# Four-layer graph network: one windowed sum for each step's four items, and layer 2's gathered rows added in PSUM

### What is the reference?

```python
# layer 1
messages = relu(x @ W_msg.T + b_msg)
aggregated = segment_sum(messages[src], dst)
# layer 2: w1 and wg split by rows into parts for h[src], h[dst] and e (64 wide)
msg_in = concatenate([h[src], h[dst], e])
messages = (silu(msg_in @ w1 + b1) @ w2 + b2) * sigmoid(msg_in @ wg + bg)
agg = segment_sum(messages, dst) / maximum(deg, 1)
# layer 3: s, v are 32 + 96 columns of the nodes, w = silu(e8 @ fc1) @ fc2
mid_scal = concatenate([w0*se*es, w3*(ve . ev)/sqrt(3)])          # 64 wide
mid_vec  = concatenate([(w1*se) x ev, (w2*es) * ve])              # 192 wide
ns, nv = segment_sum(mid_scal, dst), segment_sum(mid_vec, dst)
```

### Which lines change?

The accumulators get three more blocks at their end, so that a window of four neighbouring blocks can always be addressed. A new row in SBUF, `slot_row`, holds each item's block minus the block of its quad's first item (0 to 3). TensorE writes an item's sum into that slot of a PSUM window of four blocks, adding to what is there, and VectorE adds the window to four accumulator blocks in one instruction. The window is zeroed first: in layer 1 by two matmuls with a zero operand, in layers 2 and 3 ScalarE writes zeros to slots 1 to 3 while the first item's matmul starts slot 0 anew. In layer 2 VectorE adds `G` to the products in PSUM in place, two halves of 512 columns, and then PSUM plus `E2` to `pre2`, again two halves; before, `E2` plus `G` was formed in SBUF one step earlier.

```diff
...
+ACCB = NBT + 3
+            def window(win, j, reg):
+
+                return win[:, 0, :] if j == 0 else at(win, pe.snap(reg, min_val=0, max_val=3))
...
@@ TensorE, edges1
+                    pe.load(slots, slot_row[0:1, bass.ds(item + (LEAD - 4), RING)])
...
-                            pe.wait_ge(ph["acc_done"], 4 * q - 8)
+                            pe.wait_ge(ph["acc_done"], q - 2)
                         pe.wait_ge(ph["oh_ready"], q)
+                        for lo in (0, 2):
+                            t.matmul(win1[o][:, lo:lo + 2, :], zeros_b[0:1, :],
+                                     ones_b[0:1, 0:1].unsqueeze(2).broadcast_to([1, 2, wid]), start=True, stop=True)
...
-                            mm = t.matmul(bank[2 * o + j // 2][:, j % 2 * wid:(j % 2 + 1) * wid], oh[:, (k - 1) % 4 * 4 + j, :],
-                                          at(G1, slot), start=True, stop=True)
+                            mm = t.matmul(window(win1[o], j, slots[k % 4 * 4 + j]), oh[:, (k - 1) % 4 * 4 + j, :],
+                                          at(G1, slot), start=False, stop=True, skip_group_check=True)
...
@@ TensorE, edges2 (edges3 alike, with win3)
+                    pe.load(slots, slot_row[0:1, bass.ds(item + (LEAD - 24), RING)])
...
-                        if item(8):
-                            pe.wait_ge(ph["acc_done"], 4 * q - 28)
+                        pe.wait_ge(zero_done, q - 5)
                         pe.wait_ge(ph["msg_done"], q - 5)
                         for j in range(4):
-                            mm = t.matmul(bank[6 + (k - 6) % 2][:, j * P:(j + 1) * P], oh2(k - 6)[:, j, :],
-                                          msg2[:, (k - 6) % 3, j, :], start=True, stop=True)
+                            mm = t.matmul(window(win2[(k - 6) % 2], j, slots[k % 4 * 4 + j]), oh2(k - 6)[:, j, :],
+                                          msg2[:, (k - 6) % 3, j, :], start=(j == 0), stop=True, skip_group_check=True)
...
@@ ScalarE, edges2: between the copy of silT2 and SiLU
+                        if item(8):
+                            act.wait_ge(ph["acc_done"], q - 7)
+                        a.activation(win2[(k - 6) % 2][:, 1:4, :], nothing(3, P), ACT.Copy).then_inc(zero_done, 1)
...
@@ ScalarE, edges3: first of a step
+                        if item(6):
+                            act.wait_ge(ph["acc_done"], q - 5)
+                        a.activation(win3[k % 2][:, 1:4, :], nothing(3, L3W), ACT.Copy).then_inc(zero_done, 1)
...
@@ VectorE
-            def add_item(layer, reg, ps, before):
+            def add_window(layer, reg, win, landed_quads, before):
...
-                v.tensor_tensor(to, ps, to, ALU.add).then_inc(EDGE[layer]["acc_done"], 1)
+                v.tensor_tensor(to, win, to, ALU.add).then_inc(EDGE[layer]["acc_done"], 1)
...
@@ VectorE, edges2
                         dve.wait_ge(ph["pre_done"], q - 1)
-                        dve.wait_ge(ph["eg_done"], q - 1)
+                        dve.wait_ge(quad_in[(k - 2) % AHEAD], QUAD_BEFORE[2][(k - 2) % AHEAD] + landed(64, AHEAD, q, k, 2))
+                        pre_of = lambda j: pre_bank(2 * k - 4 + j)[:, :].rearrange("p (a f) -> p a f", f=256)
+                        for j in range(2):
+                            at_rows = (k - 2) % 4 * 4 + 2 * j
+                            v.tensor_tensor(pre_of(j), pre_of(j), G[:, at_rows:at_rows + 2, :], ALU.add).then_inc(ph["eg_done"], 1)
+                        dve.wait_ge(e_back[(k - 2) % 2], landed(64, 2, q, k, 2))
...
-                            v.tensor_tensor(pre2[:, (k - 2) % 2, 2 * j:2 * j + 2, :],
-                                            pre_bank(2 * k - 4 + j)[:, :].rearrange("p (a f) -> p a f", f=256),
+                            dve.wait_ge(ph["eg_done"], 2 * q - 3 + j)
+                            v.tensor_tensor(pre2[:, (k - 2) % 2, 2 * j:2 * j + 2, :], pre_of(j),
                                             E2[:, (k - 2) % 2, 2 * j:2 * j + 2, :], ALU.add).then_inc(ph["add_done"], 1)
                     if item(7):
-                        dve.wait_ge(ph["agg_done"], q - 6)
-                        add(0)
+                        add_window(2, regs[k % 4 * 4], win2[(k - 7) % 2], q - 6, q - 7 if item(8) else None)
...
-                    if item(1):
-                        dve.wait_ge(e_back[(k - 1) % 2], landed(64, 2, q, k, 1))
-                        dve.wait_ge(quad_in[(k - 1) % AHEAD], QUAD_BEFORE[2][(k - 1) % AHEAD] + landed(64, AHEAD, q, k, 1))
-                        to = E2[:, (k - 1) % 2, :, :].rearrange("p j f -> p (j f)")
-                        v.tensor_tensor(to, to, G[:, (k - 1) % 4 * 4:(k - 1) % 4 * 4 + 4, :].rearrange("p j f -> p (j f)"),
-                                        ALU.add).then_inc(ph["eg_done"], 1)
...
@@ VectorE, edges3: one call ahead of the wait for w_done; add(0) to add(3) before
-                        dve.wait_ge(ph["agg_done"], q - 4)
-                        add(0)
+                        add_window(3, regs[k % 4 * 4], win3[(k - 1) % 2], q - 4, q - 5 if item(6) else None)
...
```

More of the change, by code:

```diff
@@ L50 @@
 L3W = 256
-BIGW = NBT * 512
+ACCB = NBT + 3
+BIGW = NBT * 512 + 3 * 128
 QUADS = ITEMS // 4
@@ L56 @@
 AHEAD = 8
-KEEP = (NBT * (D + L3W) - RING3 * L3W) // D
+KEEP = (NBT * D + (NBT - 3) * L3W - RING3 * L3W) // D
 KEEP2, BACK2 = 6, (6, 16, 32, NBT)
@@ L95, in gnn_layers @@
         acc = [big[:, 0:NBT * 128].rearrange("p (b f) -> p b f", f=128),
[L96 to L99, removed]
+               big[:, 0:ACCB * 129].rearrange("p (b f) -> p b f", f=129),
+               big[:, 0:ACCB * 128].rearrange("p (b f) -> p b f", f=128),
+               big[:, (NBT - 3) * L3W:2 * NBT * L3W].rearrange("p (b f) -> p b f", f=L3W)]
+        Qp = big[:, ACCB * 128:ACCB * 128 + NBT * 384].bitcast(BF16).rearrange("p (b f) -> p b f", f=768)
         src_it = sb("src_it", [P, META], I32)
         rel_it = sb("rel_it", [P, META])
-        blk_row = sb("blk_row", [1, LEAD + META], I32)
-        row_row = sb("row_row", [1, LEAD + META], I32)
+        item_rows = sb("item_rows", [P, LEAD + META], I32)
+        blk_row, row_row, slot_row = item_rows[0:1, :], item_rows[32:33, :], item_rows[64:65, :]
         G = sb("G", [P, RING, 256])
@@ L108, in gnn_layers @@
         ident, ones, iota = sb("ident", [P, P]), sb("ones", [P, P]), sb("iota", [P, P])
-        ones_b = sb("ones_b", [P, P], BF16)
+        ones_b, zeros_b, zero_1 = sb("ones_b", [P, P], BF16), sb("zeros_b", [1, P], BF16), sb("zero_1", [P, 1])
         tri, iota_p, icol = sb("tri", [P, P]), sb("iota_p", [P, 1]), sb("icol", [P, CHUNKS])
@@ L162, in gnn_layers @@
         a64, eT1, E1 = view(3072, [16, 64]), view(512, [2, 2, P]), view(1024, [2, 4, 256])
-        msg3 = x_and_big[:, KEEP * D:NBT * (D + L3W)].rearrange("p (r f) -> p r f", f=L3W)
+        msg3 = x_and_big[:, KEEP * D:NBT * D + (NBT - 3) * L3W].rearrange("p (r f) -> p r f", f=L3W)
         fc_both = view(4096, [512])
@@ L171, in gnn_layers @@
         src_row = view(6144, [META]).bitcast(I32)
-        G1 = big[:, NBT * 129:NBT * 129 + RING1 * 129].rearrange("p (r f) -> p r f", f=129)
+        G1 = big[:, ACCB * 129:ACCB * 129 + RING1 * 129].rearrange("p (r f) -> p r f", f=129)
         m_row = big[:, 8 * META:9 * META].bitcast(I32)
@@ L213, in gnn_layers @@
         bank = [psum[:, i * 512:(i + 1) * 512] for i in range(8)]
+        win1 = [psum[:, i * 1024:(i + 1) * 1024].rearrange("p (s f) -> p s f", f=256)[:, :, 0:129] for i in range(2)]
+        win2 = [bank[6 + i].rearrange("p (s f) -> p s f", f=P) for i in range(2)]
+        win3 = [psum[:, (4 + 2 * i) * 512:(6 + 2 * i) * 512].rearrange("p (s f) -> p s f", f=256) for i in range(2)]
         w3 = psum[:, 2 * 512 + 256:3 * 512 + 256].rearrange("p (j c f) -> p j c f", j=4, f=MUL)
@@ L238, in gnn_layers @@
         out_done = sem("out_done")
-        bins_out = sem("bins_out")
+        zero_done = sem("zero_done")
         def Phase(name, names):
@@ L599, in _ @@
             g.memset(ones_b[:], 1.0)
+            g.memset(zeros_b[:], 0.0)
+            g.memset(zero_1[:], 0.0)
             g.memset(cnt[:], 0.0)
             g.iota(edges_of[:], [[-2, P]], base=1, channel_multiplier=0, allow_small_or_imprecise_dtypes=True)
-            g.memset(blk_row[:], 0)
-            g.memset(row_row[:], 0)
+            g.memset(item_rows[:], 0)
             pool.drain().then_inc(const_ready, 1)
@@ L650, in _ @@
                 pool.wait_ge(blocks_out, 32)
-                pool.wait_ge(bins_out, 16)
+                pool.wait_ge(sort_bin, 16)
                 pool.wait_ge(small_copied, 96)
@@ L660, in tile @@
                             held(pool, sort_out[k], t * 48)
-                        held(pool, sort_bin, t * 16)
+                        held(pool, sort_bin, t * 16 + 16)
                     pool.dma_start(s_bb[:, 0:n], blk_f[sl, :].rearrange("e o -> o e").partition_broadcast(P)).then_inc(sort_in[0], 16)
@@ L756, in _ @@
                     if n % 4 == 0 and n >= 4 * quads:
```

(52 more changed lines are left out.)

14 lines of the change are left out of this document (removed).

### What did one profiled run look like?

One profiled execution on the slowest core, in us unless ns is written; L12 is line 12 of the kernel. 1 busy time (PEld: TensorE's weight loads), 2 busy tenths in 40 slices (PEclk: granted clock), 3 DMA queues, 4 the chain that ended last, 5 costly groups with the idle time before them and its releaser, 6 DMA issues. The chain is left out here.

```text
span 6142.7 us, 109574 instructions
## 1 busy us (share of the span) xinstructions
PE 4449.1 (72%) x21313; PEld 3390.7 (55%) x21314; DVE 3454.6 (56%) x11120; ACT 1900.8 (31%) x5384; POOL 3769.1 (61%) x3284
## 2 busy tenths in 40 slices
PE   3888888888635666666677877878785776678777
PEld 2666666666423444444556666666664554455556
DVE  6655555655462233333566666666664666666666
ACT  3322222222211222222233333333333443443443
POOL 2888888888716666666246656666543555555551
PEclk8555555555566767777788888888887777776678
DMA  5666665666544555555345555555442222222221
GB/s 166 98 90 90 92 92 90 90 90 90 71 109 131 156 154 157 156 158 158 115 133 151 153 150 152 158 152 152 146 130 75 42 43 43 42 43 43 42 43 44
DMA packets 937554, 658.88 MB, mean 107 GB/s; under 512 B 402828, under 2 KB 878955, under 8 KB 934290
## 3 DMA queue, kind: packets, MB, share of 16 engines
q0 software_dynamic: 212176, 281.46, 22.9%
q1 hardware_dynamic: 722294, 372.22, 22.5%
q10 hardware_dynamic: 2812, 2.00, 0.1%
HBM read 462.32 MB, written 224.57 MB: 112 GB/s over the span
## 5 line engine op out<-in xcount | busy, mean ns | idle before, releaser
L1497 DVE TENSOR_TENSOR x_and_big<-psum,x_and_big 128x129 f32 (+2 forms) x2496 | 825.2, 331 | 1208.2 <-remote 691.5
L727 POOL DMA_INDIRECT sums<-work,idx x832 | 1286.8, 1547 | 323.2 <-issue 174.6
L759 POOL DMA_INDIRECT G<-table,src_it x832 | 906.2, 1089 | 605.7 <-DVE work L1618 301.8
L759 POOL DMA_INDIRECT G<-table,work x782 | 758.1, 969 | 592.1 <-DVE work L1663 353.7
L759 POOL DMA_INDIRECT x_and_big<-table,work x782 | 753.3, 963 | 424.2 <-issue 214.6
L896 PE MATMUL psum<-work 128*128 128x128 f32 x1664 | 629.7, 481 | 191.7 <-DVE work L1544 112.5
L990 PE MATMUL psum<-x_and_big,oh 128*128 x1664 | 613.9, 534 | 99.2 <-ACT x_and_big L1198 54.4
L1144 ACT ACTIVATE work<-psum,work 128x128 f32<-128x128 f32 x832 | 305.8, 368 | 1068.4 <-PE psum L888 688.0
L896 PEld LDWEIGHTS psum<-work 128*128 128x128 f32 x1664 | 413.0, 308 | 380.1 <-DVE work L1544 252.7
L888 PE MATMUL psum<-x_and_big,work 128*128 x1664 | 590.0, 457 | 0.0
L990 PEld LDWEIGHTS psum<-x_and_big,oh 128*128 128x128 f32 x1664 | 434.4, 274 | 209.6 <-issue 129.4
(11 more groups left out here) (240 smaller groups left out, 7653.4 us busy)
## 6 DMA issues: line engine op xcount, KB each, us to landing
work<-e_pre SPq DMA_DIRECT2D x832, 128.0 KB
e_pre<-work SPq DMA_DIRECT2D x196, 512.0 KB
G<-e_meta SPq DMA_DIRECT2D x832, 64.0 KB
work<-e_a SPq DMA_DIRECT2D x195, 128.0 KB
e_a<-in_edge_attr_dram SPq DMA_DIRECT2D x51, 488.0 KB
sums<-work,idx POOLq DMA_INDIRECT x832
G<-table,src_it POOLq DMA_INDIRECT x832
sums<-x_and_big POOLq DMA_DIRECT2D x4, 3264.0 KB
```

The lines of the kernel that those rows point to most:

```text
L727: pool.indirect_dma_start(sums[k % COPIES], bass.IndirectOffsetOnAxis(ap=idx[:, k:k + 1], axis=0), z_out[:, k, :], None, compute_op=ALU.ad ...
L759: pool.indirect_dma_start(to, None, tab, bass.IndirectOffsetOnAxis(ap=of[:, n:n + 1], axis=0)).then_inc(quad_in[n // 4 % AHEAD], 16)
L1497: v.tensor_tensor(to, ps, to, ALU.add).then_inc(EDGE[layer]["acc_done"], 1)
```

### How long did it take before?

| | us |
|---|---|
| median of three runs | 6160.3 |
| profiled execution, its own time | 6144.33 |
| its span in the trace | 6142.7 |
| PE busy | 4449.1 (72%) |
| DVE busy | 3454.6 (56%) |
| ACT busy | 1900.8 (31%) |
| POOL busy | 3769.1 (61%) |
| mean granted TensorE clock | 0.706 |

### Faster or slower?

New time over old: 1.0113, so slower.

The changed kernel takes 6230.38 us (median of six runs, 6222.5 to 6236.72), the kernel before 6159.7 us beside it (six runs). The ratio is 1.0113, 95% interval 1.01 to 1.0126: the change costs 1.1%, some 70 us.

| | before | after |
|---|---|---|
| profiled execution's span, us | 6142.7 | 6222.7 |
| layer 1: first to last store of the edge rows, us | 1151.4 | 1167.2 |
| layer 2: first to last read of the edge rows, us | 1448.7 | 1552.1 |
| layer 3: first to last start of VectorE's 384-wide product, us | 1343.6 | 1309.4 |
| PE busy, us | 4449.1 | 4479.8 |

What follows compares the result with a forecast made beforehand. It took TensorE as layer 2's busier engine, layer 3 as waiting for VectorE's products, and layer 1 as not bound by the sums. Minus 60, minus 10 and plus 25 us gave 6115 us, range 6010 to 6240.

Steps and rivals of the forecast that it cites:

- VectorE's work, "0.45 us less in layer 3, 0.3 us less in layer 2": VectorE per quad: one sum for four saves 0.45 us in layers 3 and 2; layer 2's split addition costs 0.15 us more.
- Layer 3, "minus 60 us": Layer 3: of 0.45 us off VectorE some 0.3 us a quad counts, over 208 quads, minus 60 us.
- Layer 1 and the registers, "plus 25 us": Layer 1's two zeroing matmuls and TensorE's second set of registers: together plus 25 us.
- Layer 2, "0.3 us off, hidden for the most part behind TensorE, minus 10 us": Layer 2: VectorE does 0.3 us less, mostly hidden behind TensorE, the busier engine; minus 10 us.
- The strongest way to the other side, 6265 us: Layer 3's zeroing and layer 2's longer sum cost 0.25 us in each of 416 quads; slower by over 0.2%: chance 0.35.

### Why was the prediction wrong?

**The main cause.** The loss comes from layer 2's gathered rows being added in PSUM, between TensorE's products and everything that follows. With that part alone put back the kernel took 1.0013 times the time before instead of 1.0113, so about 62 us are its. Without the window's sum the same part costs twice that: 1.0178 with sums by item, against 0.9975 with layer 2 as before. The rest is the window: beside additions in SBUF it costs layer 2 0.38%, 23 us (0.9975 to 1.0013), and nothing once its sum stands behind the message product (0.997). Layers 1 and 3 gave back 15 us of these 85.

Before, VectorE added edge and gathered rows in SBUF (1.13 us from its start to the next) behind the message product, for the quad of the next step, when nothing waited for it; now two additions of 691 ns stand between the products and pre2, ahead of the message product. In the steps under 8 us (from one message product to the next) the time that this left empty became idle time: VectorE idles 1.08 us a step ahead of its first addition, where it idled 0.15 us, and a step takes 5.97 us instead of 5.30. That the additions cost what they do by this route is argued from where the idle time lies; the runs show only that putting them back takes most of the loss away.

**VectorE's work, "0.45 us less in layer 3, 0.3 us less in layer 2".** The durations held: 415 ns four times became 1224 ns once. But the prediction added up whole durations, and VectorE starts its next instruction before the last has ended. From start to start the four sums of layer 3 took 0.33 us each and the one takes 1.14 us: 0.18 us less. In layer 2 the durations by group add up to 4.98 us a quad before and 4.61 after (717.0 us for 144, 613.7 for 133), while the time in which VectorE is busy, overlaps counted once, went from 4.43 to 4.29 us (638.3 and 571.2 us): 0.14 us less, half of what was forecast. The Trainium skill, "VectorE: DVE Perf Modes", section "The TRN2 errata — SBUF-src ops pay a fixed extra latency per instruction", gives (N+151)/0.96 ns for an fp32 `tensor_tensor` of N columns, 691 ns for 512; for 1024 an estimate from it is 1224 ns. By that formula, the trace agrees for the sum of 1024 (1224 ns) and the additions of `G` (691 ns); the sum of 512 took 687 ns and the additions of `E2` 679 ns.

**Layer 3, "minus 60 us".** It gained 34 us. The direction was right and the term too large: it took 0.3 us a quad out of a saving of 0.45, where 34 us over the 208 quads is 0.16 us, about the 0.18 us that the sum saves from start to start. TensorE's wait for VectorE's products stayed 1.2 us a quad. The zeroing by ScalarE, 0.79 us instead of 0.85, did not join the chain: of 69.2 us that TensorE idled before its sums, 4.8 were put down to it.

**Layer 1 and the registers, "plus 25 us".** Layer 1 lost 16 us; its zeroing matmuls keep TensorE busy for 0.51 us a quad, but no run takes them out. With the slots of layer 2's window fixed and no second register load the kernel came to 1.0082 instead of 1.0113, and beside additions in SBUF to 0.9996 instead of 1.0013: 10 to 19 us, and neither difference is clear of the intervals.

**Layer 2, "0.3 us off, hidden for the most part behind TensorE, minus 10 us".** This is the step that failed. Layer 2 lost 103 us. The prediction had listed what was added, 1.4 us more from the products to pre2 and a sum 0.4 us longer ahead of the message product, and then gave both the price zero in the sum, without a reason beyond TensorE being the busier engine and VectorE having idle time. VectorE's idle time was not slack: it was VectorE waiting for TensorE, inside a circle in which each engine waits for the other. The additions in PSUM cost 62 us, and the window's sum ahead of the message product 26 to 41 us: so much came back when it was moved behind the product, with additions in SBUF (1.0013 to 0.997) and in PSUM (1.0113 to 1.0046); the two overlap. A turn of the circle behind a late signal, in which the additions had no part, went from 5.51 to 5.82 us by the sum alone: from its start to that of the message product it took 0.61 us instead of 0.21. TensorE's wait for the message product went from 0.68 to 1.26 us a quad as the quad went from 6.94 to 7.52 us. That the two differences are equal is no proof: with the additions back in SBUF the wait was 0.48 us and the quad 7.30 us.

**The strongest way to the other side, 6265 us.** It put 0.25 us in each of 416 quads of layers 2 and 3, by the zeroing in layer 3 and by the longer sum ahead of the message product in layer 2. Of layer 2's part place and cause were right as far as they went: TensorE's wait for the message product grew, by 0.58 us a quad from 3300 to 4300 us, and moving that sum behind the product gave back 41 us, and 26 us with the additions in SBUF. What it left out is the additions, the larger part. Layer 3 gained 34 us. Its sum had each of the two layers lose 52 us; layer 2 lost 103.

**What stays open.** Two places were tried for the additions in PSUM. Ahead of the message product they hold it up; behind it they hold up the bank of TensorE's next products, and the kernel took 1.064 times the time before. No run separates the additional time in the chain from a cost of writing PSUM in place; their durations, 691 ns in place against 679 ns from PSUM to SBUF, leave little room for the latter. Why the window's sum helps beside additions in PSUM (1.0178 to 1.0113) and costs beside additions in SBUF (0.9975 to 1.0013) wasn't isolated either, nor why TensorE's idle time under "issue" is longer in the kernels that wait less for the message product.

### What carries over to other kernels?

An engine's busy time is the wrong currency in a software pipeline where two engines wait for each other: here VectorE was busy 0.14 us less in every quad of layer 2 and each took 0.58 us longer. For each operation ask what its result, and everything behind it in the same engine's step, is waited for by; work that can be done for the next step, behind the results that others wait for, is worth keeping there. The same instructions in another order were worth 41 us when the window's sum went behind the message product, and cost some 325 us when the four additions went there, so an order has to be tried. And when short instructions are made into one, count each from its start to the next one's start: their durations overlap, and adding them up promised 0.44 us where 0.18 were to be had.

### What did the runs show of the hardware that was not expected?

VectorE and ScalarE started several microseconds after the recorded end of the TensorE work that they wait for. In the timeline after, eight sums are recorded at 3622.66 us for 1.06 us, and the VectorE sum that waits for them starts at 3630.86, after 6.57 us of idle time; ScalarE, which waits for transpositions that TensorE made after those, starts at 3630.88. Both kernels have such waits; steps over 8 us, most of which hold one, are 62 of 171 before and 51 of 159 after. The profile names no releaser ("remote"). The Trainium skill, "Perfetto Trace Analysis", section "Tensor Engine Instruction (MATMUL, LD_WEIGHTS)", says that the end of a matmul in the profile is estimated from its size, and that the semaphore update follows the acknowledgement from PSUM; the late start of both waiting engines fits with ends that aren't observed, but no run here shows what holds the signals back.

VectorE starts its next instruction before the recorded end of the last when it waits for nothing: sums of 0.28, 0.41 and 0.69 us are followed after 0.20, 0.33 and 0.61 us (medians), 0.08 us early each time.

A zeroing of PSUM by ScalarE from one broadcast column took 492 ns for 384 columns and 789 ns for 768, 0.77 ns a column, where its copies from PSUM took 357 ns for 256 and 595 ns for 512, 0.93 ns a column.
